# Down bias and row numbers moved to VectorE, late expert weights split in halves, projections two heads earlier, fp16 norm in the feed-forward

### Which function is being tuned?

```python
x = x + _L0_xattn_ref(_layernorm(x), ctx, ...)      # 16 heads of 16, softmax(q k^T / 4) v
x = x + _L0_ffn_ref(_layernorm(x), ...)             # 16 experts, the best 4 of each token
x = x + _L1_xattn_ref(_layernorm(x), ctx, ...)      # 16 heads over the 16 blocks at one position
x = x + _L1_ffn_ref(_layernorm(x), ...)             # gated: silu(gate) * up, 768 wide
```

```python
gate = minimum(gu[..., ::2], LIMIT);  up = clip(gu[..., 1::2], -LIMIT, LIMIT)
act = (up + 1.0) * (gate * sigmoid(gate * ALPHA))
expert_out = einsum('tei,eih->teh', act, down_proj) + down_bias
```

### What does the change do?

In the experts' stage: (1) the down bias is no longer two matmuls on PE; `d_bias` is broadcast to all partitions by four DMAs of SP (512 KB each, steps -2, 1, 4, 7), and DVE writes `yout` with the bias in one instruction, in place of ACT. The zeroing of `bias_rows` on POOL goes. (2) The copy of row numbers into `now` moves from POOL to the start of DVE's step. (3) A late expert's weights are split one part a step (gate/up in even steps, down in odd ones), from step -2 to 13; ACT's order becomes sigmoid, split, `xt` of tile i+2, `a_hi`, loads. (4) The semaphores are cleared in ten parts over the last ten tiles.

```diff
-            nc.gpsimd.tensor_copy(now[:, n], row_token[:, bass.ds(i + 5, 1)]...).then_inc(idx_set, 1)      # POOL
-        nc.gpsimd.memset(bias_rows[:], 0.0).then_inc(rows_zero, 1)
-        run(pool, [alo_done, idx_set], step)
-        bank.clear(pool)
+            if isinstance(i, int) and TILES - 10 <= i < TILES:
+                bank.clear(pool, i - TILES + 10, 10)
+        run(pool, [alo_done], step)
...
         def step(i, b4):                                                                                   # DVE
-            e = late_expert(i - 1)
-            if e is not None:
-                dve.wait_ge(e_high, 2 * (e - EARLY) + 2)
-                for part, raw in zip((1, 3), route.raw_parts(e)):
-                    nc.vector.scalar_tensor_tensor(route.part(e, part), raw, WS, route.part(e, part - 1), ...)
+            if live(i, 5):
...
+                dve.wait_ge(gathered[n], at_gather(i + 1, n))
+                nc.vector.tensor_copy(now[:, n], row_token[:, bass.ds(i + 5, 1)]...).then_inc(idx_set, 1)
             if live(i, 0):
...
+            e = late_expert(i)
+            if e is not None:
+                dve.wait_ge(e_high, i + 3)
+                part = 1 + 2 * (i % 2)
+                nc.vector.scalar_tensor_tensor(route.part(e, part), route.raw_parts(e)[i % 2], WS, route.part(e, part - 1), ...)
+            if live(i, -2):
...
+                dve.wait_ge(y_done, at(i - 2))
+                dve.wait_ge(stored[b], at_store(i - 4, b))
+                nc.vector.scalar_tensor_tensor(yout[:, b], ps_y[:, b], 1.0 / WS, d_bias[:, bass.ds(e, 1)].to_broadcast([P, 2, D]),
+                                               ALU.mult, ALU.add).then_inc(y_copied, 1)
...
-                nc.tensor.matmul(ps_y[:, b, h], two_rows[:], bias_rows[:, bass.ds(e, 1)]..., start=True, stop=False)   # PE
...
-                                    start=False, stop=n == len(ops) - 1)
+                                    start=n == 0, stop=n == len(ops) - 1)
```

```diff
+        Q_AT, XT_AT, WO_AT = (4, 0, 10) if routing else (2, H - 1, 11)
-                        if k in (4, 5) and live(n):
+                        if k in (Q_AT, Q_AT + 1) and live(n):
-                        if k in (8, 9) and live(n):
+                        if k in (Q_AT + 4, Q_AT + 5) and live(n):
-                        if k in (10, 11) and live(u - 1):
+                        if k in (WO_AT, WO_AT + 1) and live(u - 1):
-                        if k in (12, 13) and live(n):
+                        if k in (Q_AT + 8, Q_AT + 9) and live(n):
+                        n = u + 4
+                        if XT_AT and k == XT_AT and live(n) and u >= 0:
+                            turn_norm(n)
-                            if not filling and 2 <= k < 6:
-                                add_expert(u + 4, k - 2)
+                            if not filling and k < 8:
+                                add_expert(u + 4, k)
```

```diff
                     for j in range(HC):
+                        if n and j == 2:                                                                   # ACT
+                            act.wait_ge(xn_done, c1 + 4 * (u + 1) + 4)
+                            act.wait_ge(xt_done, c1 + u + 1)
+                            nc.scalar.copy(xs[:, 0], xn[:]).then_inc(xsh_done, 1)
...
+                        if n and j == 1:                                                                   # POOL
+                            pool.wait_ge(xsh_done, c1 + u + 2)
+                            nc.gpsimd.tensor_tensor(xs[:, 1], xn[:], xs[:, 0], ALU.subtract).then_inc(xsl_done, 1)
...
+                        if n and j == 4:                                                                   # PE
+                            pe.wait_ge(xsl_done, c1 + u + 2)
+                            for part in range(2):
+                                for q in range(QT):
+                                    for c in range(KC):
+                                        last = nc.tensor.transpose(ps_x[:, part, c, q * P:q * P + P], xs[:, part, q, c * P:c * P + P], ident16[:])
```

More of the change, by code:

```diff
@@ L66, in again, with clear @@
         return list(self.sems.values())[self.next - 1]
-    def clear(self, pool):
-        for s in self.sems.values():
+    def clear(self, pool, part=0, parts=1):
+        for s in list(self.sems.values())[part::parts]:
             pool.sem_clear(s)
@@ L1611, in step @@
                     for j in range(HC):
-                        if n and j == 4:
-                            dve.wait_ge(xhi_done, c1 + m + 1)
-                            for c in range(KC):
-                                last = nc.vector.tensor_tensor(xlo[:, 1 - b, c], ps_x[:, c], xhi[:, 1 - b, c], ALU.subtract)
-                            last.then_inc(xlo_done, 1)
+                        if n and j == 5:
+                            dve.wait_ge(xt_done, c1 + m + 1)
+                            nc.vector.tensor_copy(xlo[:, 1 - b], ps_x[:, 1]).then_inc(xlo_done, 1)
                         if g:
@@ L1652, in _ @@
                 pe.wait_ge(flagged, 3)
-                nc.tensor.matmul(ps_x[0:1, 0, 0:1], largest[:], ones[:], start=True, stop=True).then_inc(counted, 1)
+                nc.tensor.matmul(ps_y[0:1, 0, 0:1], largest[:], ones[:], start=True, stop=True).then_inc(counted, 1)
                 pe.wait_ge(fw.low, FEED_PARTS)
```

218 lines of the change are left out of this document (105 added, 113 removed).

### Where does the old version spend its time?

One profiled execution on the slowest core, in us unless ns is written; L12 is line 12 of the kernel. 1 busy time (PEld: TensorE's weight loads), 2 busy tenths in 40 slices (PEclk: granted clock), 3 DMA queues, 4 the chain that ended last, 5 costly groups with the idle time before them and its releaser, 6 DMA issues. The chain is left out here.

```text
span 1473.9 us, 34906 instructions
## 1 busy us (share of the span) xinstructions
PE 1153.6 (78%) x11011; PEld 871.1 (59%) x11012; DVE 972.4 (66%) x2207; ACT 741.7 (50%) x1455; POOL 825.2 (56%) x983
## 2 busy tenths in 40 slices
PE   3788999999860478899999996137887888849997
PEld 2456666666540366789998885125666666625554
DVE  4878878888630477566668894446777887426652
ACT  2367667676650255455555553114555666624442
POOL 5213366766576566577767772677667772005442
PEclk9889999999985699899999999577999999979999
DMA  6533442321110146543333342654475542122221
GB/s 181 123 94 99 123 91 73 91 80 51 43 41 8 49 143 155 84 124 114 114 114 110 100 115 72 144 137 123 131 202 141 140 131 64 42 72 72 86 71 58
DMA packets 138997, 147.59 MB, mean 100 GB/s; under 512 B 39848, under 2 KB 114648, under 8 KB 138840
## 3 DMA queue, kind: packets, MB, share of 16 engines
q1 hardware_dynamic: 112144, 95.45, 22.9%
q0 software_dynamic: 17920, 37.84, 11.1%
q10 hardware_dynamic: 8800, 12.59, 3.1%
HBM read 81.82 MB, written 38.40 MB: 82 GB/s over the span
## 5 line engine op out<-in xcount | busy, mean ns | idle before, releaser
L465 ACT ACTIVATE l_pt<-l_ps_t 128x512 f32<-128x512 f32 (+1 forms) x512 | 242.8, 492 | 222.0 <-PE l_ps_t L882 214.3
L735 DVE TENSOR_REDUCE l_mx<-l_ps_s 128x2 f32<-128x512 f32 (+1 forms) x512 | 275.6, 549 | 106.5 <-PE l_ps_s L917 103.2
L1371 PE MATMUL cp_ps_g<-cp_xt,ro_wexp 128*128 128x256 f16 x1920 | 228.9, 277 | 27.0 <-ACT cp_xt L1311 17.1
L1371 PEld LDWEIGHTS cp_ps_g<-cp_xt,ro_wexp 128*128 x1920 | 185.6, 99 | 56.2 <-issue 32.8
L1229 POOL DMA_INDIRECT cp_rows<-moe_rows,cp_now x160 | 163.9, 1025 | 93.9 <-POOL cp_now L1224 66.1
L384 POOL DMA_INDIRECT l_picked<-expert_rows,l_slots x128 | 142.0, 1110 | 38.6 <-issue 37.2
L408 POOL DMA_INDIRECT row_tokens<-l_token_id,ro_pos x128 | 125.8, 983 | 42.4 <-issue 42.3
L1287 DVE TENSOR_SCALAR cp_gate<-cp_ps_g,ex_g_bias 128x256 f32<-128x256 f32 x160 | 69.9, 478 | 89.7 <-PE cp_ps_g L1371 89.7
L917 PE MATMUL l_ps_s<-ro_wexp 96*128 96x256 f16 x512 | 103.3, 287 | 25.1 <-issue 8.1
L1320 ACT CAST cp_a_hi<-cp_act_f 128x512 f16<-128x512 f32 x80 | 49.4, 618 | 142.1 <-DVE cp_act_f L1296 140.5
L1234 POOL TENSOR_TENSOR cp_a_lo<-cp_act_f,cp_a_hi 128x512 f16<-128x512 f32 x80 | 95.8, 1197 | 35.8 <-ACT cp_a_hi L1320 34.6
(11 more groups left out here) (246 smaller groups left out, 2835.5 us busy)
## 6 DMA issues: line engine op xcount, KB each, us to landing
expert_rows<-cp_yout SPq DMA_DIRECT2D x80, 256.0 KB
l_cin<-in_ctxT SPq DMA_DIRECT2D x32, 256.0 KB
x<-l_yout SPq DMA_DIRECT2D x64, 128.0 KB
ro_wexp<-l_nat SPq DMA_DIRECT2D x48, 128.0 KB
ro_wexp<-l_nat SPq DMA_DIRECT2D x96, 64.0 KB
l_qs<-l_nat SPq DMA_DIRECT2D x48, 128.0 KB
l_ks<-l_nat SPq DMA_DIRECT2D x96, 64.0 KB
ro_raw<-in_gate_up ACTq DMA_DIRECT2D x10, 512.0 KB, 4.7
```

The source lines that it names most:

```text
L465: nc.scalar.activation(pt[:, h % 8], ps_t[:, at % 2, :, 0:span], ACT.Exp).then_inc(exp_done, 1)
L735: nc.vector.reduce_max(mx[:, n % 2, :, 8 * (k % 2) + k // 2], ps_s[:, at % 2, :, 0:span], AX_X).then_inc(max_done, 1)
L1371: last = nc.tensor.matmul(ps_g[:, b, m], route.wexp[:, bass.ds(e, 1), cols:cols + P].rearrange("p o n -> p (o n)"), xt[:, b, part, c], sta ...
```

### How long did it take before?

| | before |
|---|---|
| median of 3 runs | 1481.9 us (1477.23 to 1494.9) |
| the profiled execution | 1475.79 us, of which its span 1473.9 us |
| granted TensorE clock in it, mean | 0.92 of 2.4 GHz |
| busy over the span | PE 1153.6 (78%), DVE 972.4 (66%), POOL 825.2 (56%), ACT 741.7 (50%) |
| experts, span 605 to 785 us | PE busy 180.00 of 180 |
| second attention, 949 to 1244 | PE busy 218.39 of 295, DVE 214.12, POOL 200.71 |
| feed-forward, 1316 to 1470 | PE busy 139.98 of 154 |

### Did it help?

The kernel now needs 3.9% less time.

The changed kernel takes 1429.8 us (median of 4 runs, 1423.5 to 1436.4); the kernel before, in 4 runs, 1488.4. The ratio is 0.961, with a 95% interval of 0.953 to 0.970: 58 us, or 4%, faster. A ratio leaves out runs that lie over 1.5% above the fastest of their kernel, which touches the last experiment alone.

What follows compares the result with a forecast made beforehand. PE was taken to bound the steady experts, a ring of engines the second attention. Terms -18.6 - 12 - 4 - 25 + 11 = -48.6 took 1475.8 to 1427; with the median 6 higher, 1430 us was said, range 1404 to 1466.

Steps and rivals of the forecast that it cites:

- Steady experts: Expert tiles after the first 16: bias matmuls off PE, 4.38 us a tile with PE still the bound, -18.6 us.
- ACT and POOL lose work: Steady experts: DVE's turn grows to 4.0 us, under 4.38, the other two engines do less, so PE stays the bound.
- First 16 tiles: Late experts: one low half a tile, behind `act_f`, no longer stops a gate; 93 us against 105, -12.
- The third of the remaining time: First 16 tiles: of 40 us of slot tables and waits for splits and loads, 14 were kept, by choice.
- End of the experts: Semaphore clears spread over ten tiles: the barrier falls at 914.3 us instead of 918.0, -4.
- Second attention: Earlier projections end the wait for stacked keys: -21 over 13 units, -6 at the start, 2 given back; -25 us.
- The floor: Second attention: POOL's 1.62 us of avoidable idle a unit can go, so a unit takes no less than 18.0 us.
- POOL's ring: Rival, second attention: POOL's turn stays at 18.5 us, gain only 5 to 10, total 1442 to 1447; chance 0.14.
- Feed-forward: ACT's copy of `xn` delays silu(2): +7 us over seven units, +2.2 ahead of the first, about 2 once; +11.
- the blocked row copy: Rival, experts: DVE's row copy waits for POOL's a_lo, 5.3 us a tile, +39 instead of -18.6, about 1490; chance 0.16.
- DVE did not become the bound: Rival, experts: DVE's turn is 4.6 us instead of 4.0, no steady gain, total 1446 to 1450; chance 0.08.
- the feed-forward was not free: Rival: the feed-forward costs nothing, transposes at j = 4 fill PE's wait, total 1416 to 1419; chance 0.08.

Runs made afterwards that it cites:

- the last experiment: Changed kernel with the feed-forward of before, four `yout` buffers and `next_weights` moved to steps 68 to 75: median 1424.1 us, ratio 0.958 to the kernel before.

### Why was the prediction right, point by point?

1430 was forecast and 1429.8 measured. The changed stages gave 49.9 in the profiled executions, with 48.6 forecast, and that much is the working; but its terms erred in both directions. That the last number fits to 0.2 is luck: the executions of the changed kernel lie 13 us apart, its profiled one lies 6.6 above its median where I had put it 6 below, and the kernel before came out at 1488.4 and not at 1481.9.

- **Steady experts, -18.6 forecast, -14.4 measured.** The mechanism is shown: 4.38 a tile to the hundredth, DVE waiting 0.3 to 0.7 for PE, and two matmuls put back give 4.60. What was missing is the stall at tiles 17 to 21, 5 us net. The part that failed is "ACT and POOL lose work": with the evacuation DVE also took over its wait for the store of two tiles before, and behind that wait stands the next gate. I did not ask what is queued behind the waiting instruction. That the later tiles lose their 4.79 when POOL loses the copy holds, by the run with the copy back on POOL; what the 4.79 was made of, products held by a_lo, I had not seen.
- **First 16 tiles, -12 forecast, -18.7 measured,** past my bound of -17. The third of the remaining time that I kept as slot tables and waits was a choice, and too much: the gates come mostly 4.9 to 5.2 apart with a half each, near DVE's sum of 4.95, though some of that is row copies held by a_lo, and only three, behind parts of the slot tables, 6.3 to 7.0. The rest is 5 us, not 14. The waits for splits did go, as said: DVE waited 20.7 us ahead of its low halves for ACT's high parts before and 2.4 after, and PE 6.7 for the last low half, in an interval of 13.95, and now 0.7. No run separates the halves from the rest of the stage's change.
- **End of the experts, -4 forecast, -4.1 measured.** Through POOL's clears, as said, but by a misread row: what I took for the clears is the drain behind them. The 95 clears took 6.4 us before (907.26 to 913.65) ahead of a drain of 4.3; now 9 of them are left beside the last a_lo, and the drain, 5.0, is not shorter but begins 4.4 behind the last gate instead of 10.2. SP bounds the rest, as forecast.
- **Second attention, -25 forecast, -25.2 measured,** by other terms than mine, so the match is partly luck. The start gave 9.4 in the first interval and took 3.5 ahead of it, -5.9 net in the executions compared (forecast -6). The steady part gave 17, forecast 21 less 2; but I put it all to the projections and their 1.72 a unit, and the run with the old projections gives them 0.67 a unit, the additions 0.56. A wait in a ring isn't worth its length. The floor was named rightly, POOL's ring, but at 18.0 it was too high: units of 17.4 to 18.4, with 1.7 idle.
- **Feed-forward, +11 forecast, +11.9 measured.** The loop's mechanism is shown in each step: `xn` alone takes 1.38, silu(2) stands behind the copy, PE idles 1.61 (I said 1.7), and with the copy behind silu(2) the period is back at 17.64. Around the loop the sum was kinder than its terms: the first gate product comes 1.8 later (forecast 2.2), the second unit's 5.6 more (forecast 3 with its share of the loop), the six after it 5.5 in all (forecast 6), and the end gave 1.0 back.
- **The rivals.** In the steady tiles the blocked row copy did not come about, by 0.12 to 0.27 us; in ten of the first 16 tiles, and in two more, it did, up to 1.12. The run that delays the copy by 0.16 to 0.33 shows that it was a true alternative for the whole stretch (37 us more in tiles 16 to 79; I had put it at 58). The argument against it was half right: both follow `act_f` at fixed distances, so the order is settled anew in each tile, and a copy that was late in one (tile 21) is in front again in the next. POOL's ring holds the second attention, but at 17.4 instead of 18.5. DVE did not become the bound, and the feed-forward was not free.

### What carries over to other kernels?

When an evacuation moves to another engine, its waits move too: ask what stands behind each of them in the new queue, above all a wait for a store. A wait seen in a ring of engines is an upper bound of what its removal gives; the next link decides, and it can be read from the engine whose only idle time is the answer to its own work. Where two engines follow the same event and meet at a shared port, compare the distances at which each follows it, in hundredths of a microsecond: here 0.2 us settled, tile by tile, whether a copy took 0.16 or 1.1.

### What did the runs show that I had not expected?

*A filler at the start sets the first attention.* POOL fills two tensors there, and DVE turns the mask into a bias when the mask has landed. POOL and DVE of the changed kernel:

```profile
15.22 3.51 POOL L366 MEMSET ro_wexp<- 96x4096 f32 x1
18.68 3.51 POOL L367 MEMSET l_v<- 128x4096 f32 x1
...
16.07 7.07 DVE L599 TENSOR_SCALAR l_mbias<-ro_raw 128x1024 bf16<-128x1024 int32 x1 [2.20 <-issue]
```

In the kernel before the same instruction began at 14.01, ahead of the fills, and took 0.69. In the fourteen profiles it is one or the other: where it took 0.69, the first attention ended between 482 and 488 us (six), where it took 6.9 to 8.9, between 491 and 498 (eight). With the run that fixes the order, this accounts for most of the +10.5 of the first row of the table, which the change has nothing to do with, and it shows how far two single profiled executions can mislead: 39 us between the spans, 58 between the medians.

*A small copy and a large price.* The row copy of 128x2 elements takes 0.16 us or 1.14, by 0.2 us of difference in its start; the experts' tile then takes 4.38 or 5.0. The kernel before had a slower state of another kind, from 785 us on at 4.79: there a_lo had slid under DVE's product, and stayed there for some 20 tiles without a change of the work.

*Small moves.* A few moves of 8 KB each, in packets of 16 bytes, held back what DVE needs from SP's other moves: sixteen of them 9.2 us for stores of 256 KB, or 5.0 for loads of 1 KB where four buffers spare the stores, and eight at the end 10.5 for stores. That it is the size of their packets was not tested.
